# Layer norms of a graph network: 1/std over four columns and a diagonal, and edge-row sums one tick later

## Chip, cores and metric

The kernel runs on one core of a Trainium2 chip. The metric is the device time of one execution in microseconds; lower is better.

## What is computed

The reference is a two-layer graph network over 6250 nodes and 206,250 edges (sorted by target), feature width 128:

```
h = x @ W_enc.T + b_enc
for l in range(2):
    m = relu(concat(h[row], h[col]) @ Wm1[l].T + bm1[l]) @ Wm2[l].T + bm2[l]
    agg = segment_sum(m, col)
    upd = concat(h, agg) @ Wu[l].T + bu[l]
    h = layer_norm(h + upd) * gamma[l] + beta[l]
return layer_norm(x + h @ W_out.T + b_out)
```

So each node has one layer norm in layer 0 and two in layer 1.

## The kernel before

Features lie on partitions and nodes along the columns. The 6272 padded nodes are cut into 13 chunks (`CHUNK`), twelve of 508 columns and a last one of 176. A prologue (to about 667 us) encodes the nodes, splits the edges and writes tables to DRAM. Edges are of two kinds. A *dense* edge is the one that a target node has in one of 49 windows of 127 source nodes; *left-over* edges, the rest, are packed into 180 rows of three tiles of 128.

**The tick.** Each layer is one loop that every engine runs in the same order, over `P.ticks` = 325 ticks, 25 for each chunk, two source windows a tick. Nothing but semaphores ties the engines. In tick u:
- TensorE (PE) first does the dense work: six bf16 products of up to 508 columns (L692, three parts of two windows) into one of two pairs of PSUM banks. It may do so as soon as VectorE has taken tick u-2's (`t_ready`). Then, if a row is due in u, it picks the target terms of that row (L704, `pick`; it waits until VectorE has taken the row before, as there is one bank). Then it sums the row that was due `SUM_LAG` ticks before into the bank `summed` (L715, `sum_up`), for which VectorE must have added the row before (`added`). Then comes one step of the node work below.
- VectorE (DVE) adds the target term to the dense products (L1256, `with_b`), adds source and target terms of a due row (L1285), does relu and sum over windows of tick u-1 (L1269), adds the summed row that was due `ADD_LAG` ticks before to `acc` (L1297, `add_row`), makes one-hots for coming batches of four rows (L1236, L1243), and then does its step of the node work.
- ScalarE (ACT) does the relu of the due row (L916), two passes of 2032 columns that make one-hots every second tick (L905, L894), and its step.
- GpSimd (POOL) gathers source rows (L521) into eight slots, released by L1285; SyncE (SP) issues loads, among them h and x of a chunk four ticks ahead of its node work.

Rows are due (`P.tau`) eight ticks before the ticks that hold their targets, about one in 1.7 ticks, in the first ten ticks of a layer in each.

**The node work** of a chunk (`post`) begins `POST_AT` = 4 ticks after its last dense tick and has up to `POST_STEPS` steps k, one a tick, beside the dense work of the next chunk. With two banks, `post_a` and `post_b`: k=2 three fp32 products for the update (L646 to L648), k=3 and 4 `u_s` and its mean (L1183, L654), deviation (L1222), its square (L881); k=7 the average of the squares over the 128 features by a product with a 128x128 matrix of 1/128 (L657, each sum on all partitions), the root of 508 columns on ScalarE (L885), the reciprocal of them on VectorE (L1226); k=8 the multiplication (L1193) and h (L854). In layer 0, k=9 to 13 make the tables of the next layer (products L554, L560; `full` L1071, `rest` L1077, `low` L1083; copies L783, L788; stores L794 to L806). In layer 1, k=9 to 14 do the output product (L668), its `u_s` (L1210) and the second norm (L671, L674, the multiplication L1218, the store of y L877). An engine's step k waits for what the others did in theirs; a lower step number on one engine may wait for a higher one on another, since TensorE is ahead.

The order on VectorE around the row that is added:

```
if u < U:
    with_b(u)
if u in P.row_at:
    with_picked(P.row_at[u])
if 1 <= u <= U:
    relu_add(u - 1)
if u - ADD_LAG in P.row_at:
    add_row(P.row_at[u - ADD_LAG])
```

Of the kernel before, what the change touches and what calls it, by code (L numbers as in the profile page):

```python
# [4 lines left out]
WIN = 127  # L5
# [16 lines left out]
TB_SLOTS = 3  # L22
PRE_SLOTS = 4
AHEAD = 8
SUM_LAG = 3
ADD_LAG = 3
POST_AT = 4
POST_STEPS = 19
LREL_ROWS = 36
FB_WIN = 128  # L30
FB_TILES = 4
# [53 lines left out]
def build(nc, d, nodes, edges):  # L85
# [15 lines left out]
    with ctx:  # L101
# [45 lines left out]
        u_s = sb("u_s", [FEAT, CHUNK])  # L147
        dev = sb("dev", [FEAT, CHUNK])
        sq = sb("sq", [FEAT, CHUNK])
        h_new = sb("h_new", [FEAT, 2, CHUNK])  # L150
        ab_full = sb("ab_full", [128, 2, 2, 2 * FEAT])
        ab_rest = sb("ab_rest", [128, 2, 2, 2 * FEAT])
# [24 lines left out]
        with ExitStack() as counted:  # L177
# [92 lines left out]
        acc_ready, acc_cleared, agg_ready, agg_kept, upd_ready, u_ready, mean_ready, dev_ready, sq_ready, var_ready = (  # L270
            sem(n) for n in ("acc_ready", "acc_cleared", "agg_ready", "agg_kept", "upd_ready", "u_ready", "mean_ready",
                             "dev_ready", "sq_ready", "var_ready"))
        std_ready, rstd_ready, norm_ready, proj_ready, y_ready, y_stored = (
            sem(n) for n in ("std_ready", "rstd_ready", "norm_ready", "proj_ready", "y_ready", "y_stored"))
        hc_in, xc_in = sem("hc_in"), sem("xc_in")

        A_PIECE = 7
# [26 lines left out]
        def spread_cols(ap, n):  # L304

            return ap.rearrange("p (o k) -> p o k", o=1).broadcast_to([128, n, ap.shape[1]])

        def norm(layer, c, again):
            return c if layer == 0 else NC + 2 * c + again
# [237 lines left out]
        def _(pe):  # L547
# [82 lines left out]
            pe.wait_ge(late_in, LATE)  # L630
            pe.sem_inc(pro_done, 1)

            def post(layer, c, k):
                n, w = layer * NC + c, P.width(c)
                if k == 2:
                    pe.wait_ge(acc_ready, n + 1)
                    pe.wait_ge(hc_in, 32 * (n + 1))
                    if layer == 0 and c:
                        pe.wait_ge(bt_kept, NC + c)
                        pe.wait_ge(full_ready, NS + min(2 * c, NS))  # L640
                    elif layer and c:
                        pe.wait_ge(std_ready, norm(1, c, 0))
                    elif layer:
                        pe.wait_ge(bt_kept, 2 * NC)
                        pe.wait_ge(full_ready, 2 * NS)
                    mm(post_a[:, 0:w], w_m2[:, layer, :], at_chunk(acc, c), start=True, stop=False)  # L646
                    mm(post_a[:, 0:w], bm2_row[:, layer, :], deg[:, 0:w], start=False, stop=True).then_inc(agg_ready, 1)
                    mm(post_b[:, 0:w], w_uh[:, layer, :], hc[:, 0:w], start=True, stop=False)  # L648
                elif k == 4:
                    pe.wait_ge(agg_kept, n + 1)  # L650
                    mm(post_b[:, 0:w], w_ua[:, layer, :], agg_s[:, 0:w], start=False, stop=True).then_inc(upd_ready, 1)
                elif k == 5:
                    pe.wait_ge(u_ready, norm(layer, c, 0) + 1)
                    mm(post_a[:, 0:w], averager[:, :], u_s[:, 0:w], start=True, stop=True).then_inc(mean_ready, 1)  # L654
                elif k == 7:
                    pe.wait_ge(sq_ready, norm(layer, c, 0) + 1)
                    mm(post_b[:, 0:w], averager[:, :], sq[:, 0:w], start=True, stop=True).then_inc(var_ready, 1)  # L657
                elif k == 10 and layer == 0:
                    pe.wait_ge(h_ready, NC + n + 1)
                    nat(1, 2 * c, post_a)  # L660
                    if 2 * c + 1 < NS:
                        nat(1, 2 * c + 1, post_b)
                elif k == 12 and layer == 0:
                    pe.wait_ge(full_ready, NS + 2 * c + 1)
                    b_turned(1, c, post_a)
                elif k == 10:
                    pe.wait_ge(h_ready, NC + n + 1)
                    mm(post_a[:, 0:w], w_out[:, :], h_new[:, (NC + n) % 2, 0:w], start=True, stop=True).then_inc(proj_ready, 1)  # L668
                elif k == 11 and layer == 1:
                    pe.wait_ge(u_ready, norm(1, c, 1) + 1)  # L670
                    mm(post_b[:, 0:w], averager[:, :], u_s[:, 0:w], start=True, stop=True).then_inc(mean_ready, 1)  # L671
                elif k == 13 and layer == 1:
                    pe.wait_ge(sq_ready, norm(1, c, 1) + 1)
                    mm(post_a[:, 0:w], averager[:, :], sq[:, 0:w], start=True, stop=True).then_inc(var_ready, 1)  # L674

            def dense_layers():
                for layer in range(LAYERS):
# [91 lines left out]
        def _(act):  # L769
# [65 lines left out]
            def post(layer, c, k):  # L835
                n, w = layer * NC + c, P.width(c)
                if k == 1:
                    act.wait_ge(agg_ready, n + 1)
                    if layer and c:
                        act.wait_ge(y_stored, 16 * c)  # L840
                    go(agg_s[:, 0:w], post_a[:, 0:w], ACT.Copy).then_inc(agg_kept, 1)
                elif k == 4:
                    square(norm(layer, c, 0), w)
                elif k == 6:
                    root(norm(layer, c, 0), w, post_b)
                elif k == 8:
                    nn = NC + n
                    bu, gamma, beta = (cols[:, 2 + 3 * layer + j:3 + 3 * layer + j] for j in range(3))
                    act.wait_ge(norm_ready, n + 1)
                    if layer == 0:  # L850
                        act.wait_ge(h_stored[nn % 2], 16 * (nn // 2))
                    elif c < 2:
                        act.wait_ge(h_stored[nn % 2], 16 * stored_by(2 * NC, nn % 2))
                    go(h_new[:, nn % 2, 0:w], dev[:, 0:w], ACT.Identity, bias=beta, scale=gamma).then_inc(h_ready, 1)  # L854
                elif k == 9 and layer == 0:
                    store_h(1, c)
                    hi(NS + 2 * c)
                elif k == 10 and layer == 0:
                    if 2 * c + 1 < NS:
                        hi(NS + 2 * c + 1)  # L860
                    mid(NS + 2 * c)
                elif k == 11 and layer == 0:
                    if 2 * c + 1 < NS:
                        mid(NS + 2 * c + 1)
                elif k == 12 and layer == 0:
                    b_turned(1, c, post_a)
                    store_tables(1, 2 * c)
                elif k == 13 and layer == 0:
                    if 2 * c + 1 < NS:
                        store_tables(1, 2 * c + 1)  # L870
                elif k == 10:
                    square(norm(1, c, 1), w)
                elif k == 12:
                    root(norm(1, c, 1), w, post_a)
                elif k == 14 and layer == 1:
                    act.wait_ge(y_ready, c + 1)
                    act.dma_start(at_chunk(d["yT"], c), y_out[:, 0:w]).then_inc(y_stored, 16)  # L877

# [3 lines left out]

            def root(m, w, var):
                act.wait_ge(var_ready, m + 1)
                go(sq[:, 0:w], var[:, 0:w], ACT.Sqrt, bias=eps_col[:, 0:1]).then_inc(std_ready, 1)  # L885

            def dense_layers():
                for layer in range(LAYERS):
# [59 lines left out]
        def _(dve):  # L948
# [7 lines left out]


            V.memset(ones_col[:, :], 1.0)
            V.memset(averager[:, :], 1.0 / FEAT)
            V.memset(eps_col[:, :], EPS)  # L960
            V.memset(ones[:, :], 1.0)
# [213 lines left out]
            def post(layer, c, k):  # L1175
# [12 lines left out]
                    deviation(norm(layer, c, 0), w, post_a)  # L1188
                elif k == 7:
                    inverse(norm(layer, c, 0), w)  # L1190
                elif k == 8:
                    dve.wait_ge(rstd_ready, norm(layer, c, 0) + 1)
                    V.tensor_tensor(dev[:, 0:w], sq[:, 0:w], dev[:, 0:w], ALU.mult).then_inc(norm_ready, 1)  # L1193
                elif k == 9 and layer == 0:
                    full(1, NS + 2 * c, post_a)
                elif k == 10 and layer == 0:
                    if 2 * c + 1 < NS:
                        full(1, NS + 2 * c + 1, post_b)
                    rest(NS + 2 * c)
                elif k == 11 and layer == 0:  # L1200
                    if 2 * c + 1 < NS:
                        rest(NS + 2 * c + 1)
                    low(NS + 2 * c)
                elif k == 12 and layer == 0:
                    if 2 * c + 1 < NS:
                        low(NS + 2 * c + 1)
                elif k == 9:
                    dve.wait_ge(proj_ready, c + 1)
                    dve.wait_ge(xc_in, 16 * (c + 1))
                    V.scalar_tensor_tensor(u_s[:, 0:w], post_a[:, 0:w], cols[:, 1:2], xc[:, 0:w], ALU.add, ALU.add  # L1210
                                           ).then_inc(u_ready, 1)
                elif k == 10:
                    deviation(norm(1, c, 1), w, post_b)
                elif k == 13 and layer == 1:
                    inverse(norm(1, c, 1), w)
                elif k == 14 and layer == 1:
                    dve.wait_ge(rstd_ready, norm(1, c, 1) + 1)
                    V.tensor_tensor(y_out[:, 0:w], sq[:, 0:w], dev[:, 0:w], ALU.mult).then_inc(y_ready, 1)  # L1218

            def deviation(m, w, mean):  # L1220
                dve.wait_ge(mean_ready, m + 1)
# [1 line left out]

            def inverse(m, w):
                dve.wait_ge(std_ready, m + 1)
                V.reciprocal(sq[:, 0:w], sq[:, 0:w]).then_inc(rstd_ready, 1)  # L1226

            def dense_layers():
                folds = [0]
# [202 lines left out]
```

## Time and profile before

| | before |
|---|---|
| median of 3 runs (range) | 2942.82 us (2942.24 to 2944.79) |
| the profiled execution: its time / its span | 2952.22 / 2950.4 us |
| mean granted TensorE clock of the span | 0.789 |
| busiest engines | VectorE 86%, TensorE 68%, ScalarE 51%, GpSimd 44% |

The span runs from the first to the last instruction. A granted clock of 1 is 2.4 GHz; TensorE runs at that or at half of it, and a mean between the two says how the time was shared. "Idle before" is the time for which an engine had nothing to do ahead of an instruction, with what ended it. A matmul with fp32 operands shows as two records.

### The profile page before, as it was taken

The numbers are of one execution on the slowest core, as the hardware profiler recorded it, in microseconds if no ns is written. First come the engines' busy times: TensorE is split into PE (matmuls) and PEld (weight loads), VectorE is DVE, ScalarE is ACT, GpSimd is POOL, SyncE is SP. The second block draws the span as 40 slices with busy tenths as digits, with TensorE's granted clock in tenths as the row PEclk, the third lists the DMA queues.
The fourth block names the chain that finished last, engine by engine and source line by source line (L and its number), as shares of the span: only waits on it lengthen the run. The fifth ranks groups of instructions, "written<-read, shape, count | busy, mean of one in ns | idle before, by whom it ended". The sixth has DMA issues, their size and how long they took to land.

```text
span 2950.4 us, 34453 instructions
## 1 busy us (share of the span) xinstructions
PE 2004.7 (68%) x10998; PEld 1161.4 (39%) x10998; DVE 2549.5 (86%) x3278; ACT 1496.9 (51%) x1312; POOL 1284.0 (44%) x1088
## 2 busy tenths in 40 slices
PE   0038668656877777777777764777777777778776
PEld 0026557543434344433334342434344333334333
DVE  9997888878988999898889884998889889889986
ACT  0001111116766667666666654765666556666653
POOL 0000000017755666565565405765566555556520
PEclk9995555558888888888888886978978878788886
DMA  2002112126455545455444436544444444444421
GB/s 72 0 15 58 43 49 57 34 74 214 148 148 148 159 136 146 128 162 148 136 137 142 121 74 203 169 143 125 127 138 146 136 122 125 123 144 138 137 73 29
DMA packets 259297, 341.43 MB, mean 116 GB/s; under 512 B 158784, under 2 KB 190887, under 8 KB 259111
## 3 DMA queue, kind: packets, MB, share of 16 engines
q1 hardware_dynamic: 124936, 232.52, 25.2%
q0 software_dynamic: 34560, 70.85, 9.2%
q10 hardware_dynamic: 99616, 35.79, 4.6%
q8 instruction: 92, 1.51, 0.2%
q14 instruction: 93, 0.76, 0.1%
HBM read 302.47 MB, written 36.55 MB: 115 GB/s over the span
## 4 chain that ended last, share of the span: by engine, by line
DVE 43%; PE 29%; issue 17%; ACT 5%; ACTq 2%; DVEq 2%; DMA 1%; SPq 0%
DVE d_acc L1269 14%; PE ps L692 10%; DVE t_sum L1256 8%; PE ps L715 6%; DVE pre L1285 5%; PE ps L554 2%; DVE goods L1109 2%; ACT oh L905 2%; PE ps L597 2%; DVE same L1004 2%; DVE same L1005 2%; ACT tb L894 2%; PE ps L589 2%; ACTq L801 1%; DVE oh_p L1118 1%
## 5 line engine op out<-in xcount | busy, mean ns | idle before, releaser
L521 POOL DMA_INDIRECT rows<-a_table,src_ix x1080 | 1279.0, 1184 | 1549.6 <-issue 916.1
L692 PE MATMUL ps<-oh,a_win 128*128 128x508 bf16 (+1 forms) x3822 | 1077.5, 429 | 183.7 <-DVE t_sum L1256 139.3
L1256 DVE TENSOR_TENSOR t_sum<-ps,bt 128x1016 f32<-128x1016 f32 (+3 forms) x650 | 737.2, 1134 | 143.7 <-PE ps L692 123.4
L1269 DVE SCALAR_TENSOR_TENSOR d_acc<-t_sum,d_acc 128x1016 f32<-128x1016 f32 (+1 forms) x624 | 707.2, 1133 | 0.2
L692 PEld LDWEIGHTS ps<-oh,a_win 128*128 128x128 bf16 x3822 | 415.5, 118 | 708.6 <-issue 392.1
L905 ACT ACTIVATE oh<-tb,part 128x2032 bf16<-128x2032 bf16 (+3 forms) x338 | 607.1, 1797 | 23.5 <-issue 13.6
L894 ACT ACTIVATE tb<-tb,part 128x2032 bf16<-128x2032 bf16 (+3 forms) x338 | 606.6, 1796 | 19.5 <-DMA tb<-t_dram 14.9
L715 PE MATMUL ps<-oh_e,pre 128*128 128x42 f32 x2160 | 343.1, 308 | 261.3 <-DVE acc L1297 251.4
L916 ACT ACTIVATE pre<-pre 128x384 f32<-128x384 f32 x360 | 186.9, 519 | 586.8 <-DVE pre L1285 558.4
L715 PEld LDWEIGHTS ps<-oh_e,pre 128*128 128x128 f32 x2160 | 322.3, 221 | 326.4 <-ACT pre L916 263.9
L704 PE MATMUL ps<-b_win,oh_t 128*128 128x128 bf16 x1080 | 134.6, 240 | 160.5 <-DVE pre L1285 134.7
L1285 DVE TENSOR_TENSOR pre<-rows,ps 128x384 f32<-128x384 f32 x360 | 195.4, 543 | 24.3 <-PE ps L704 24.3
L589 PE MATMUL ps<-goods,oh_p 128*128 128x9 bf16 x1620 | 124.3, 203 | 134.1 <-DVE oh_s L1120 134.1
L704 PEld LDWEIGHTS ps<-b_win,oh_t 128*128 128x128 bf16 x1080 | 96.3, 109 | 291.8 <-issue 223.1
L589 PEld LDWEIGHTS ps<-goods,oh_p 128*128 128x128 bf16 x1620 | 120.6, 159 | 177.6 <-DVE oh_s L1120 141.5
L597 PE MATMUL ps<-oh_d,oh_s 128*128 128x42 bf16 x1620 | 163.5, 263 | 0.0
L1226 DVE RECIPROCAL sq<-sq 128x508 f32<-128x508 f32 (+1 forms) x39 | 123.5, 3165 | 24.6 <-ACT sq L885 24.5
L597 PEld LDWEIGHTS ps<-oh_d,oh_s 128*128 128x128 bf16 x1620 | 136.9, 151 | 0.0
L783 ACT ACTIVATE ab_parts<-ab_full 127x512 bf16<-127x512 f32 x50 | 31.3, 627 | 196.5 <-DVE ab_full L1071 150.4
L1118 DVE TENSOR_TENSOR oh_p<-rep,place 128x2304 bf16<-128x2304 bf16 x90 | 121.3, 1348 | 0.0
L818 ACT ACT_TABLE_LOAD x1 | 1.3, 1283 | 201.5 <-PE ps L612 201.5
L566 PE MATMUL ps<-ident,dup 128*128 128x128 bf16 x13 | 1.5, 310 | 143.6 <-DVE dup L1007 143.6
(148 smaller groups left out, 1598.8 us busy)
## 6 DMA issues: line engine op xcount, KB each, us to landing
tb<-t_dram SPq DMA_DIRECT2D x288, 508.0 KB, 3.8
lrel_w<-lrel_dram SPq DMA_DIRECT2D x90, 384.0 KB
rows<-a_table,src_ix POOLq DMA_INDIRECT x1080
b_win<-b_table SPq DMA_DIRECT2D x360, 31.5 KB
ap_dram<-ab_parts ACTq DMA_DIRECT2D x50, 192.0 KB
a_win<-ap_dram SPq DMA_DIRECT2D x14, 672.0 KB, 14.9
b_table<-ab_parts ACTq DMA_DIRECT2D x100, 84.0 KB
a_table<-ab_full ACTq DMA_DIRECT2D x50, 128.0 KB
```

The lines of the kernel that those rows point to most:

```text
L521: pool.indirect_dma_start(out=rows[:, n % ROW_SLOTS, t * FEAT:(t + 1) * FEAT], out_offset=None, in_=a_table[layer][:, :], in_offset=bass.I ...
L589: last = mm(pack_ps[:, k % 2, to:to + CAP_TILES * 3], oh_p[:, q, :, first_j + j], goods[:, k % 2, (r % SEG) * ROW_TILES + j, :, :].rearran ...
L597: last = mm(t_ps[:, r % 4, 0:SPAN], oh_s[:, q, :, first_j + j], oh_d[:, q, :, first_j + j], start=(j == 0), stop=(j == ROW_TILES - 1))
L692: last = mm(dense_ps[:, 2 * (uu % 2) + i, 0:w], a_win[:, s, t, :], oh[:, gg % TB_SLOTS, at:at + w], start=(t == 0), stop=(t == PARTS - 1))
L704: last = mm(picked[:, t * FEAT:(t + 1) * FEAT], oh_t[:, q, at:at + TILE], b_win[:, n % ROW_SLOTS, :], start=True, stop=True)
L715: last = mm(summed[:, 0:SPAN], pre[:, n % PRE_SLOTS, t * FEAT:(t + 1) * FEAT], oh_e[:, q, (r % BATCH) * CAP_TILES + t, :], start=(t == 0), ...
L894: go(tb[:, g % TB_SLOTS, 0:n * w], tb[:, g % TB_SLOTS, 0:n * w], ACT.Abs, bias=part[:, 4:5]).then_inc(apart_ready, 1)
L905: go(oh[:, g % TB_SLOTS, 0:n * w], tb[:, g % TB_SLOTS, 0:n * w], ACT.Relu, bias=part[:, 5:6], scale=-1.0).then_inc(oh_ready, 1)
L916: go(pre[:, n % PRE_SLOTS, :], pre[:, n % PRE_SLOTS, :], ACT.Relu).then_inc(msg_ready, 1)
L1256: V.tensor_tensor(unit_cols(t_sum[:, uu % 2, :], n, w), dense_ps[:, b:b + n, 0:w], spread_cols(at_chunk(bt, c), n), ALU.add).then_inc(t_re ...
L1269: V.scalar_tensor_tensor(d_acc[:, 0:n * w], t_sum[:, uu % 2, 0:n * w], 0.0, d_acc[:, 0:n * w], ALU.max, ALU.add).then_inc(d_ready, 1)
L1285: V.tensor_tensor(pre[:, n % PRE_SLOTS, :], rows[:, n % ROW_SLOTS, :], picked[:, 0:CAP], ALU.add).then_inc(pre_ready, 1)
```

## The change

**Norms.** TensorE now averages the squares with the nodes on partitions: the squares of 127 nodes are the stationary operand and one column of 1/128 the moving one (`var_cols`), so four products leave the variances of a chunk as 127 partitions by four columns. ScalarE takes the root and VectorE the reciprocal of these four columns. VectorE then multiplies the identity by each column into a 127 x 508 matrix that holds 1/std on the diagonal of each block, and TensorE multiplies it by a matrix of ones (`scales`, a new step), which puts each node's 1/std on all 128 partitions of PSUM. The last multiplication reads it there. The multiplication moves from step 8 to 9, the steps behind it from 9 to 13 move by one, and in layer 1 the second norm's last steps to 16 (`POST_STEPS` 20).

**Sums.** `SUM_LAG` goes from 3 to 4, while `ADD_LAG` stays 3.

The diff, cut to its core (steps that only get a number one higher are left out):

```diff
-SUM_LAG = 3
+SUM_LAG = 4
 ADD_LAG = 3
 POST_AT = 4
-POST_STEPS = 19
+POST_STEPS = 20
...
+        std = sb("std", [128, 4])
+        rstd = sb("rstd", [128, 4])
+        ones_wide = sb("ones_wide", [128, FEAT])
...
+        def blocks(w):
+            return -(-w // WIN)
...
+            def var_cols(m, w, out):
+
+                pe.wait_ge(sq_ready, m + 1)
+                for b in range(blocks(w)):
+                    last = mm(out[0:WIN, b:b + 1], sq[:, b * WIN:(b + 1) * WIN], averager[:, 0:1], start=True, stop=True)
+                last.then_inc(var_ready, 1)
+
+            def scales(m, w, out):
+
+                pe.wait_ge(diag_ready, m + 1)
+                n = blocks(w) * WIN
+                mm(out[:, 0:n], ones_wide[0:WIN, :], sq[0:WIN, 0:n], start=True, stop=True).then_inc(scale_ready, 1)
...
                         pe.wait_ge(std_ready, norm(1, c, 0))
+                        pe.wait_ge(y_ready, c)
...
                 elif k == 7:
-                    pe.wait_ge(sq_ready, norm(layer, c, 0) + 1)
-                    mm(post_b[:, 0:w], averager[:, :], sq[:, 0:w], start=True, stop=True).then_inc(var_ready, 1)
-                elif k == 10 and layer == 0:
+                    var_cols(norm(layer, c, 0), w, post_b)
+                elif k == 9:
+                    scales(norm(layer, c, 0), w, post_a)
+                elif k == 11 and layer == 0:
...
-                elif k == 13 and layer == 1:
-                    pe.wait_ge(sq_ready, norm(1, c, 1) + 1)
-                    mm(post_a[:, 0:w], averager[:, :], sq[:, 0:w], start=True, stop=True).then_inc(var_ready, 1)
+                elif k == 14 and layer == 1:
+                    var_cols(norm(1, c, 1), w, post_a)
+                elif k == 16 and layer == 1:
+                    scales(norm(1, c, 1), w, post_b)
...
-                go(sq[:, 0:w], var[:, 0:w], ACT.Sqrt, bias=eps_col[:, 0:1]).then_inc(std_ready, 1)
+                go(std[0:WIN, 0:blocks(w)], var[0:WIN, 0:blocks(w)], ACT.Sqrt, bias=eps_col[0:WIN, 0:1]).then_inc(std_ready, 1)
...
-                elif k == 8:
-                    dve.wait_ge(rstd_ready, norm(layer, c, 0) + 1)
-                    V.tensor_tensor(dev[:, 0:w], sq[:, 0:w], dev[:, 0:w], ALU.mult).then_inc(norm_ready, 1)
-                elif k == 9 and layer == 0:
+                elif k == 9:
+                    dve.wait_ge(scale_ready, norm(layer, c, 0) + 1)
+                    V.tensor_tensor(dev[:, 0:w], dev[:, 0:w], post_a[:, 0:w], ALU.mult).then_inc(norm_ready, 1)
+                elif k == 10 and layer == 0:
                     full(1, NS + 2 * c, post_a)
...
-                elif k == 13 and layer == 1:
+                elif k == 14 and layer == 1:
                     inverse(norm(1, c, 1), w)
-                elif k == 14 and layer == 1:
-                    dve.wait_ge(rstd_ready, norm(1, c, 1) + 1)
-                    V.tensor_tensor(y_out[:, 0:w], sq[:, 0:w], dev[:, 0:w], ALU.mult).then_inc(y_ready, 1)
+                elif k == 16 and layer == 1:
+                    dve.wait_ge(scale_ready, norm(1, c, 1) + 1)
+                    V.tensor_tensor(y_out[:, 0:w], dev[:, 0:w], post_b[:, 0:w], ALU.mult).then_inc(y_ready, 1)
...
                 dve.wait_ge(std_ready, m + 1)
-                V.reciprocal(sq[:, 0:w], sq[:, 0:w]).then_inc(rstd_ready, 1)
+                n = blocks(w)
+                V.reciprocal(rstd[0:WIN, 0:n], std[0:WIN, 0:n]).then_inc(rstd_ready, 1)
+                dve.wait_ge(rstd_ready, m + 1)
+                V.tensor_tensor(sq[0:WIN, 0:n * WIN].rearrange("p (b n) -> p b n", n=WIN),
+                                ident[0:WIN, 0:WIN].rearrange("p (o n) -> p o n", o=1).broadcast_to([WIN, n, WIN]),
+                                rstd[0:WIN, 0:n].rearrange("p (b o) -> p b o", o=1).broadcast_to([WIN, n, WIN]), ALU.mult
+                                ).then_inc(diag_ready, 1)
```

## Rows read from the trace of the kernel before

**Rows 1.** The page's part 1: busy us, share of the span, instructions.
```profile
PE 2004.7 (68%) x10998; PEld 1161.4 (39%) x10998; DVE 2549.5 (86%) x3278; ACT 1496.9 (51%) x1312; POOL 1284.0 (44%) x1088
```

**Rows 2.** Stretches of two layers: us, then busy us of PE, PEld, DVE, ACT, POOL; granted clock; DMA.
```profile
667.00:1690.00 1023.00, 765.00 (x3488) 403.92 (x3489) 906.15 (x1145) 678.89 (x568) 625.61 (x528) 0.84 0.50 148
...
1830.00:2860.00 1030.00, 773.92 (x3451) 397.76 (x3448) 918.01 (x1113) 660.89 (x537) 609.56 (x508) 0.83 0.45 133
```

**Rows 3.** Waits: engine, line, waited for: us in total, times, longest.
```profile
PE ps L715 <- DVE acc L1297: 251.4, 125, 6.7
...
DVE t_sum L1256 <- PE ps L692: 123.4, 66, 13.5
...
DVE sq L1226 <- ACT sq L885: 24.5, 25, 1.9
...
DVE acc L1297 <- DVE acc L1276: 3.2, 14, 0.6
```

**Rows 4.** Groups by shape: line, operation, out<-in, count | busy us, mean ns | idle before.
```profile
L1226 DVE RECIPROCAL sq<-sq 128x508 f32<-128x508 f32 x36 | 119.7, 3325 | 19.0 <-ACT sq L885 18.9
...
L1243 DVE TENSOR_TENSOR oh_e<-iota,lrel 128x504 f32<-128x504 f32 x90 | 60.8, 675 | 0.0
...
L657 PE MATMUL ps<-sq,averager 128*128 128x508 f32 x48 | 29.9, 710 | 0.0
...
L1222 DVE TENSOR_TENSOR dev<-u_s,ps 128x508 f32<-128x508 f32 x36 | 24.4, 678 | 26.1 <-PE ps L654 18.1 <-PE ps L671 8.0
...
L885 ACT ACTIVATE sq<-ps,eps_col 128x508 f32<-128x508 f32 x36 | 24.0, 668 | 7.0 <-PE ps L674 4.3 <-PE ps L657 2.7
...
L1193 DVE TENSOR_TENSOR dev<-sq,dev 128x508 f32<-128x508 f32 x24 | 16.3, 681 | 0.0
...
L1226 DVE RECIPROCAL sq<-sq 128x176 f32<-128x176 f32 x3 | 3.8, 1253 | 5.6 <-ACT sq L885 5.6
...
L831 ACT ACTIVATE lrel_o<-ps 108x128 bf16<-108x128 f32 x5 | 1.2, 275 | 51.0 <-PE ps L627 51.0
...
L1055 DVE TENSOR_SCALAR unfit<-found 128x1 f32<-128x1 f32 x1 | 0.2, 153 | 0.0
```

**Rows 5.** Groups of VectorE, layer 0, 667 to 1690 us; columns as in rows 4.
```profile
L1071 DVE TENSOR_TENSOR ab_full<-ps,bm_nat 127x512 f32<-127x512 f32 x20 | 13.7, 685 | 25.0 <-PE ps L554 25.0
```

**Rows 6.** Groups of VectorE, layer 1, 1830 to 2860 us; columns as in rows 4.
```profile
L1222 DVE TENSOR_TENSOR dev<-u_s,ps 128x508 f32<-128x508 f32 x22 | 14.9, 678 | 15.6 <-PE ps L654 8.9 <-PE ps L671 6.7
...
L1210 DVE SCALAR_TENSOR_TENSOR u_s<-ps,cols,xh 128x508 f32<-128x508 f32 x11 | 8.2, 745 | 23.8 <-PE ps L668 23.8
```

**Rows 7.** Timeline of an ordinary stretch: start us, us, engine, line, operation [idle before].
```profile
1529.98 1.22 DVE L1256 TENSOR_TENSOR t_sum<-ps,bt 128x1016 f32<-128x1016 f32 x1
...
1532.70 0.19 DVE L1297 TENSOR_TENSOR acc<-acc,ps 128x42 f32 x1
...
1533.04 0.83 PE L715 MATMUL ps<-oh_e,pre 128*128 128x42 f32 x6 [1.48 <-DVE acc L1297]
...
1533.70 1.46 PE L692 MATMUL ps<-oh,a_win 128*128 128x508 bf16 x6
...
1535.00 0.33 PE L704 MATMUL ps<-b_win,oh_t 128*128 128x128 bf16 x3
...
1535.65 0.19 DVE L1297 TENSOR_TENSOR acc<-acc,ps 128x42 f32 x1
```

**Rows 8.** Timeline behind a reciprocal; columns as in rows 7.
```profile
1500.23 3.33 DVE L1226 RECIPROCAL sq<-sq 128x508 f32<-128x508 f32 x1 [0.91 <-ACT sq L885]
...
1506.13 0.19 DVE L1297 TENSOR_TENSOR acc<-acc,ps 128x42 f32 x1
...
1506.46 1.48 PE L715 MATMUL ps<-oh_e,pre 128*128 128x42 f32 x6 [6.75 <-DVE acc L1297]
...
1507.74 2.75 PE L692 MATMUL ps<-oh,a_win 128*128 128x508 bf16 x6
...
1510.27 0.53 PE L704 MATMUL ps<-b_win,oh_t 128*128 128x128 bf16 x3
...
1512.52 0.69 DVE L1071 TENSOR_TENSOR ab_full<-ps,bm_nat 127x512 f32<-127x512 f32 x1 [2.66 <-PE ps L554]
```

More of the change, by code:

```diff
@@ L272, in build @@
                              "dev_ready", "sq_ready", "var_ready"))
-        std_ready, rstd_ready, norm_ready, proj_ready, y_ready, y_stored = (
-            sem(n) for n in ("std_ready", "rstd_ready", "norm_ready", "proj_ready", "y_ready", "y_stored"))
+        std_ready, rstd_ready, diag_ready, scale_ready, norm_ready, proj_ready, y_ready, y_stored = (
+            sem(n) for n in ("std_ready", "rstd_ready", "diag_ready", "scale_ready", "norm_ready", "proj_ready", "y_ready",
+                             "y_stored"))
         hc_in, xc_in = sem("hc_in"), sem("xc_in")
@@ L662, in post @@
                         nat(1, 2 * c + 1, post_b)
[L663 removed]
+                elif k == 13 and layer == 0:
                     pe.wait_ge(full_ready, NS + 2 * c + 1)
                     b_turned(1, c, post_a)
[L666 removed]
+                elif k == 11:
                     pe.wait_ge(h_ready, NC + n + 1)
                     mm(post_a[:, 0:w], w_out[:, :], h_new[:, (NC + n) % 2, 0:w], start=True, stop=True).then_inc(proj_ready, 1)
[L669 removed]
+                elif k == 12 and layer == 1:
                     pe.wait_ge(u_ready, norm(1, c, 1) + 1)
                     mm(post_b[:, 0:w], averager[:, :], u_s[:, 0:w], start=True, stop=True).then_inc(mean_ready, 1)
[L672 to L674 removed]
+                elif k == 14 and layer == 1:
+                    var_cols(norm(1, c, 1), w, post_a)
+                elif k == 16 and layer == 1:
+                    scales(norm(1, c, 1), w, post_b)
             def dense_layers():
@@ L854, in post @@
                     go(h_new[:, nn % 2, 0:w], dev[:, 0:w], ACT.Identity, bias=beta, scale=gamma).then_inc(h_ready, 1)
-                elif k == 9 and layer == 0:
+                elif k == 10 and layer == 0:
                     store_h(1, c)
                     hi(NS + 2 * c)
-                elif k == 10 and layer == 0:
+                elif k == 11 and layer == 0:
                     if 2 * c + 1 < NS:
@@ L861, in post @@
                     mid(NS + 2 * c)
-                elif k == 11 and layer == 0:
+                elif k == 12 and layer == 0:
                     if 2 * c + 1 < NS:
                         mid(NS + 2 * c + 1)
-                elif k == 12 and layer == 0:
+                elif k == 13 and layer == 0:
                     b_turned(1, c, post_a)
                     store_tables(1, 2 * c)
-                elif k == 13 and layer == 0:
+                elif k == 14 and layer == 0:
                     if 2 * c + 1 < NS:
                         store_tables(1, 2 * c + 1)
-                elif k == 10:
+                elif k == 11:
                     square(norm(1, c, 1), w)
-                elif k == 12:
+                elif k == 13:
                     root(norm(1, c, 1), w, post_a)
-                elif k == 14 and layer == 1:
+                elif k == 16 and layer == 1:
                     act.wait_ge(y_ready, c + 1)
@@ L958, in _ @@
             V.memset(ones_col[:, :], 1.0)
+            V.memset(ones_wide[:, :], 1.0)
             V.memset(averager[:, :], 1.0 / FEAT)
@@ L1190, in post @@
                     inverse(norm(layer, c, 0), w)
-                elif k == 8:
-                    dve.wait_ge(rstd_ready, norm(layer, c, 0) + 1)
-                    V.tensor_tensor(dev[:, 0:w], sq[:, 0:w], dev[:, 0:w], ALU.mult).then_inc(norm_ready, 1)
-                elif k == 9 and layer == 0:
+                elif k == 9:
+                    dve.wait_ge(scale_ready, norm(layer, c, 0) + 1)
+                    V.tensor_tensor(dev[:, 0:w], dev[:, 0:w], post_a[:, 0:w], ALU.mult).then_inc(norm_ready, 1)
+                elif k == 10 and layer == 0:
                     full(1, NS + 2 * c, post_a)
-                elif k == 10 and layer == 0:
+                elif k == 11 and layer == 0:
                     if 2 * c + 1 < NS:
@@ L1199, in post @@
                     rest(NS + 2 * c)
-                elif k == 11 and layer == 0:
+                elif k == 12 and layer == 0:
                     if 2 * c + 1 < NS:
@@ L1203, in post @@
                     low(NS + 2 * c)
-                elif k == 12 and layer == 0:
+                elif k == 13 and layer == 0:
                     if 2 * c + 1 < NS:
                         low(NS + 2 * c + 1)
-                elif k == 9:
+                elif k == 10:
                     dve.wait_ge(proj_ready, c + 1)
@@ L1211, in post @@
                                            ).then_inc(u_ready, 1)
-                elif k == 10:
+                elif k == 11:
                     deviation(norm(1, c, 1), w, post_b)
-                elif k == 13 and layer == 1:
+                elif k == 14 and layer == 1:
                     inverse(norm(1, c, 1), w)
-                elif k == 14 and layer == 1:
-                    dve.wait_ge(rstd_ready, norm(1, c, 1) + 1)
-                    V.tensor_tensor(y_out[:, 0:w], sq[:, 0:w], dev[:, 0:w], ALU.mult).then_inc(y_ready, 1)
+                elif k == 16 and layer == 1:
+                    dve.wait_ge(scale_ready, norm(1, c, 1) + 1)
+                    V.tensor_tensor(y_out[:, 0:w], dev[:, 0:w], post_b[:, 0:w], ALU.mult).then_inc(y_ready, 1)
             def deviation(m, w, mean):
```

## The prediction

> **What bounds the kernel now.** I read the share of each engine first: VectorE (DVE) is busy for 2549.5 of 2950.4 us, TensorE (PE) for 2004.7 [rows 1]. Then the stretches: in the main part of each layer VectorE works 906 of 1023 and 918 of 1030 us, 89%, at a granted TensorE clock of 0.84 and 0.83, so TensorE is at its lower level (1.2 of 2.4 GHz) for about a third of the time [rows 2]. VectorE bounds, and what it idles there, 229 us, is what waits can still give or take. Third the waits: TensorE waits 251.4 us for VectorE's addition of a row of left-over edges (L1297) before it may sum the next row (L715), and VectorE waits 123.4 us for dense products (L1256) [rows 3]. The first wait costs time only where it makes the products late. Last the timeline, for how far ahead TensorE is.
>
> In an ordinary tick the wait of TensorE is harmless: it sat 1.48 us until an addition, summed the row in 0.83, did its six products in 1.46, and all were done before VectorE wanted them [rows 7]. Around a reciprocal it is not. TensorE had nothing to do for 6.75 us until the addition at 1506.13, the row's sum then took 1.48 and the products 2.75 us, twice their time, and VectorE waited 2.66 us at L1071 for the products of step 10 that came behind [rows 8].
>
> **Part one: the norms, VectorE.** Removed: 36 reciprocals of 508 columns, 119.7 us, and 3 of 176, 3.8 us [rows 4]; together 123.5. Added per norm:
> - A reciprocal of 4 columns. It isn't in the trace. From the two sizes one column costs (3325-1253)/332 = 6.24 ns and the rest 155 ns, so 0.18 us (bounds: 0.15, the one-column L1055, and 1.25, the narrow reciprocal) [rows 4]. 39 x 0.18 = 7.0.
> - A wait of VectorE for its own result: L1297 behind L1276 sat 3.2 us in 14 [rows 3], 0.23 each; I take 0.2, so 7.8 (0 to 9). The diagonal is queued behind it, and all of VectorE.
> - The diagonal, 508 columns with both inputs spread. L1243 spreads both in the same way over 504 columns: 675 ns [rows 4]. 36 x 0.68, and 3 x 0.42 for 254 columns, 25.7 (bounds: 0.6 and 1.2 us each).
> The multiplication now takes its factor from PSUM. L1193 does it from SBUF in 681 ns, L1222 with a PSUM input takes 678 [rows 4]: nothing. The Trainium skill ("VectorE: DVE Perf Modes", the section on the TRN2 errata) says that a PSUM source costs 62 cycles more than one in SBUF, which would be an estimate of 39 x 65 ns = 2.5 us; these two rows don't show it, and the sum goes by the rows. The memset is 0.2.
> Sum: -123.5 + 7.0 + 7.8 + 25.7 + 0.2 = **-82.8 us** of VectorE, all of it in the engine's own order and so on the path wherever VectorE bounds.
>
> **Part one: ScalarE, TensorE, and the moved steps.** The root shrinks from 668 ns to that of 4 columns, near the 275 ns of L831, the smallest copy on ScalarE [rows 4]: 0.4 less, straight off the wait at L1226, 24.5 us in 25 [rows 3]: **-10** (0 to -24). One averaging product (two records of 710 ns, overlapping) gives way to four with one column; six of L715's small ones take 0.83 us, so eight records take about 1.1: no change. The product with the diagonal is new, about as long as L657's, some 1.1 us at the high clock and 2 at the low, 43 us or more in all. I cost it at nothing: it is queued at step 9, the diagonal was made at the end of step 7, and VectorE needs it at the end of step 9, so about two ticks of nearly 3 us lie between; behind it waits only the dense work of step 10. Without that cover it costs its 43 us. The wait for y of the chunk before is met ten ticks earlier: nothing.
> The steps behind move by one or two ticks with all they issue: store of h, two sets of six table stores per chunk on ScalarE's queue, the store of y. The tables are read when the next layer begins and y's buffer 10 ticks later; SP's loads of h and x wait for the last u, now step 10, and come at step 21. All fit into the 25 ticks of a chunk. POOL's gathers wait for VectorE's L1285, which comes sooner. The last chunk's steps run alone, after the dense work; there the narrow reciprocal's 1.25 us gives way to about as much of small operations and a matmul. Nothing, +-1 us for each of 3 norms.
>
> **Waits that go.** The stall in rows 8 comes once per chunk: L1071 25.0 us in layer 0 [rows 5] and L1210 23.8 in layer 1 [rows 6], 48.8. With 2.3 us less on VectorE and no wait for the addition, TensorE starts its step-10 (now 11) work near two us sooner and likelier at the high clock. What is late next is the product itself, about 1.1 us, behind the row's sum: I keep a third, **-32** (0 to -49). L1222 waits for the mean behind the same sums, 15.6 us in layer 1 [rows 6] and less in layer 0: **-10** (0 to -20).
>
> **Part two: the sum one tick later.** ADD_LAG stays 3 while SUM_LAG becomes 4, so VectorE's addition in tick u needs a sum that TensorE does in its tick u+1, behind that tick's products and pick. This wait is new (no row shows L1297 waiting for TensorE). Behind it stand the next L1256, the one-hots and all norm steps; TensorE's products two ticks on, ScalarE's relu and POOL's gathers wait for those. In rows 7 the products of u+1 could start when L1256 of u-1 ends, 1531.2. At the high clock 1.30 for them, 0.17 pick, 0.83 sum: done at 1533.5, and the addition stands at 1535.65: 2 us in hand. At the low clock (rows 8's 2.75, 0.5, 1.48) it is 1535.9: even, or 0.2 late. A second low tick adds TensorE's backlog. From start to start it needs 2.53 us for the products and 1.28 for a sum [rows 8], with 0.5 for a pick and 360 rows in 650 ticks (0.55 a tick) 2.53 + 0.55 x 1.78 = 3.5 us a tick; VectorE takes 2.95 from addition to addition [rows 7]. So a wait of 0 to 0.8 for a third of 360 rows; 120 x 0.45 = **+54** (0 to 96). At step 2 three long products go ahead of the next tick's: VectorE stalls there today already at L1256, and where a row is due (0.55 x 24 = 13 times) sum and pick, 1.0 us, now come on top: **+13** (0 to 26). But a VectorE held at the addition no longer waits at L1256, whose stalls on TensorE are 123.4 us [rows 3]; a fifth of them, as most arise outside such ticks: **-24** (0 to -48).
>
> **Sum.** -82.8 - 10 - 32 - 10 + 54 + 13 - 24 = -91.8 us. The profiled execution took 2952.2 (span 2950.4 and 1.8 around it), 9.4 above the median of 2942.8; the difference is applied to the median: **2851 us**. Differences under 0.2% (6 us) can't be told from none here.
>
> **Rivals.**
> 1. *The waits nearly all go.* TensorE is no longer held, stays at the high clock, and the new wait hardly appears. For it: 2 us in hand in rows 7. Against: a third of the time at the low level, which one more matmul per norm won't end. -82.8 - 24 - 49 - 20 + 13 = -163: 2780. Chance 0.2.
> 2. *Half is handed back.* The new wait at its bound of 0.8 x 120 and 13, the step-10 stalls nearly kept (-15): -82.8 - 10 - 15 + 109 - 24 = -23: 2920 (with the stalls of step 10 gone as forecast, 2903). For it: lead at the low clock is nil. Chance 0.16.
> 3. *Slower: TensorE sets the pace at the low clock.* Place: the addition L1297. Today a late tick is absorbed, since VectorE wants only the products, a tick later; with the sum wanted at once a low tick costs the whole 0.6 us between TensorE's and VectorE's tick. A third of 650 ticks x 0.6 = 130, and 13, against 93 gained: +50, about 2993. It decides when more than 80 of those 130 us are exposed. Against it: a low spell also has ticks without a row, in which TensorE catches up. Chance 0.08.
> That the change doesn't do what it says I rule out but for the unknown prices: the reciprocal would have to cost its upper bound of 1.25 us for 42 us of the gain to go.
>
> **How the numbers follow.** Forecast 0.56, its own range 2815 to 2890 by the terms' bounds. Rivals 1 and 2 are taken into the range for the most part, rival 3 is left out: 2780 to 2925. Faster: 0.56 + 0.2 + nearly all of rival 2 = 0.90; the border of rivals 2 and 3 gives 0.03 for no difference; slower 0.07.
>
> **What would show it.** VectorE's busy time near 2467 us; no L1226 of 3.3 us, in its place a short one and a diagonal near 0.68; a new wait of L1297 for L715, under 100 us in all, most of it at the low clock and at step 2; TensorE's wait for L1297 near nothing; L1071 and L1210 with less than half their waits; granted clock in the layers at least 0.83. Wrong would be: a wait at L1297 above 150 us (rival 3), a diagonal well above 0.7, or VectorE waiting for the product with the diagonal.

## The result and the profile after

The changed kernel takes 2723.66 us (2720.87 to 2727.38, 4 runs) against 2942.53 beside it: 0.9257 of the time (95% interval 0.9241 to 0.9273), 219 us less. The forecast was 2851 with a range of 2780 to 2925: the way was right, the gain was more than twice what was forecast, and the time lies 56 us below the range. The profiled execution took 2727.38 us, its span is 2725.5.

The page's part 1, and the stretches of the two layers that answer to rows 2 (us; busy us of PE, PEld, DVE, ACT, POOL; granted clock; DMA share and GB/s):

```profile
PE 1897.5 (70%) x11298; PEld 1150.7 (42%) x11298; DVE 2458.1 (90%) x3318; ACT 1482.5 (54%) x1312; POOL 1306.0 (48%) x1088
```
```profile
667.00:1580.00 913.00, 703.66 (x3507) 388.57 (x3508) 859.48 (x1131) 662.33 (x558) 629.34 (x520) 0.90 0.55 163
...
1715.00:2640.00 925.00, 718.59 (x3641) 394.15 (x3642) 868.52 (x1141) 657.07 (x540) 634.88 (x525) 0.92 0.52 154
```

VectorE works 91.4 us less than in [rows 1], as forecast. But it also idles less: 2725.5 - 2458.1 = 267 us in place of 401. In the layers its idle time is 54 + 56 us where it was 229 [rows 2]. The granted clock rose from 0.84 and 0.83 to 0.90 and 0.92.

The waits that answer to rows 3 (L1327 is the addition, L1286 the first operation on the products, L738 the row's sum, L715 the products, L1251 the short reciprocal, L1207 and L1246 `u_s` and the deviation):

```profile
PE ps L715 <- DVE t_sum L1286: 214.7, 250, 2.9
...
DVE acc L1327 <- PE ps L738: 60.3, 44, 6.2
...
DVE t_sum L1286 <- PE ps L715: 26.4, 10, 13.5
...
PE ps L738 <- DVE acc L1327: 9.7, 27, 1.6
...
DVE rstd L1251 <- ACT std L908: 9.6, 13, 1.8
...
DVE u_s L1207 <- PE ps L672: 8.2, 6, 3.5
...
DVE dev L1246 <- PE ps L675: 3.5, 6, 1.0
...
DVE dev L1246 <- PE ps L693: 2.0, 4, 1.0
```

Four more waits of the kernel before, to compare:

```profile
PE ps L692 <- DVE t_sum L1256: 139.3, 138, 4.0
...
DVE u_s L1183 <- PE ps L651: 23.5, 24, 3.5
...
DVE dev L1222 <- PE ps L654: 20.0, 10, 3.5
...
DVE dev L1222 <- PE ps L671: 9.0, 7, 2.5
```

TensorE hardly waits for the addition any more (9.7 us for 251.4). It waits more for VectorE to take products (214.7 us for 139.3), which is a wait ahead of a tick's work and not in its middle. VectorE's wait for products fell by 97 us, while the new wait at the addition is 60.

The groups by shape that answer to rows 4:

```profile
L651 PE MATMUL ps<-sq,ones_wide 127*128 127x508 f32 x72 | 45.9, 724 | 7.5 <-DVE sq L1253 7.2
L644 PE MATMUL ps<-averager,sq 128*127 128x1 f32 x300 | 45.9, 273 | 4.3 <-ACT sq L904 4.3
...
L1253 DVE TENSOR_TENSOR sq<-ident,rstd 127x508 f32<-127x508 bf16 x36 | 24.9, 690 | 1.2
...
L1217 DVE TENSOR_TENSOR dev<-dev,ps 128x508 f32<-128x508 f32 x24 | 16.2, 674 | 0.0
...
L908 ACT ACTIVATE std<-ps,eps_col 127x4 f32<-127x4 f32 x36 | 8.8, 246 | 2.6 <-PE ps L644 2.6
...
L1251 DVE RECIPROCAL rstd<-std 127x4 f32<-127x4 f32 x36 | 6.2, 172 | 4.3 <-ACT std L908 4.3
```

The prices of the new operations are near their forecast: reciprocal 172 ns (forecast 180), diagonal 690 (680), root 246 (275, so 11% less). VectorE has no wait ahead of L1217, so the product with the diagonal (L651) is covered, as forecast. VectorE's wait for its own reciprocal is the idle time before L1253: 1.2 us in 36, not 0.2 each.

The stalls of step 10 that answer to rows 5 and 6, in the stretches above:

```profile
L1095 DVE TENSOR_TENSOR ab_full<-ps,bm_nat 127x512 f32<-127x512 f32 x20 | 13.6, 681 | 0.3 <-PE ps L561 0.3
```
```profile
L1246 DVE TENSOR_TENSOR dev<-u_s,ps 128x508 f32<-128x508 f32 x21 | 14.2, 676 | 1.2 <-PE ps L675 0.6 <-PE ps L693 0.6
...
L1234 DVE SCALAR_TENSOR_TENSOR u_s<-ps,cols,xh 128x508 f32<-128x508 f32 x11 | 8.1, 738 | 1.6 <-PE ps L690 1.6
```

### The profile page after: what moved, and what is told of

The parts are those of the page before. It is cut to its first block, busy times and chain, and to the rows that moved or that the text cites. A ratio compares the mean times of both kernels' runs of the same rounds, so it can differ in the third digit from the quotient of the medians.

```text
span 2725.5 us, 35105 instructions
## 1 busy us (share of the span) xinstructions
PE 1897.5 (70%) x11298; PEld 1150.7 (42%) x11298; DVE 2458.1 (90%) x3318; ACT 1482.5 (54%) x1312; POOL 1306.0 (48%) x1088
## 4 chain that ended last, share of the span: by engine, by line
DVE 46%; PE 30%; issue 16%; ACT 2%; ACTq 2%; DMA 2%; DVEq 1%; SPq 0%
DVE d_acc L1299 12%; PE ps L715 11%; DVE t_sum L1286 11%; PE ps L738 5%; DVE pre L1315 5%; DVE goods L1133 2%; PE ps L604 2%; DVE same L1029 2%; DVE same L1028 2%; PE ps L561 2%; ACTq L824 2%; PE ps L596 2%; PE ps L727 2%; DMA b_win<-b_table 1%; DVE oh_p L1142 1%
## 5 line engine op out<-in xcount | busy, mean ns | idle before, releaser
L528 POOL DMA_INDIRECT rows<-a_table,src_ix x1080 | 1300.9, 1205 | 1322.5 <-issue 918.5
L715 PE MATMUL ps<-oh,a_win 128*128 128x508 bf16 (+1 forms) x3822 | 986.3, 398 | 258.7 <-DVE t_sum L1286 214.7
L1286 DVE TENSOR_TENSOR t_sum<-ps,bt 128x1016 f32<-128x1016 f32 (+3 forms) x650 | 738.6, 1136 | 45.0 <-PE ps L715 26.4
L715 PEld LDWEIGHTS ps<-oh,a_win 128*128 128x128 bf16 x3822 | 373.4, 108 | 726.2 <-issue 286.5
L939 ACT ACTIVATE pre<-pre 128x384 f32<-128x384 f32 x360 | 187.1, 520 | 488.6 <-DVE pre L1315 480.6
L738 PEld LDWEIGHTS ps<-oh_e,pre 128*128 128x128 f32 x2160 | 316.7, 210 | 57.7 <-issue 31.6
L738 PE MATMUL ps<-oh_e,pre 128*128 128x42 f32 x2160 | 311.1, 291 | 12.1 <-DVE acc L1327 9.7
L727 PE MATMUL ps<-b_win,oh_t 128*128 128x128 bf16 x1080 | 126.7, 230 | 208.3 <-DVE pre L1315 181.6
L727 PEld LDWEIGHTS ps<-b_win,oh_t 128*128 128x128 bf16 x1080 | 86.8, 101 | 325.6 <-issue 245.1
L1315 DVE TENSOR_TENSOR pre<-rows,ps 128x384 f32<-128x384 f32 x360 | 195.4, 543 | 25.1 <-PE ps L727 25.1
L1327 DVE TENSOR_TENSOR acc<-acc,ps 128x42 f32 x360 | 69.1, 192 | 66.6 <-PE ps L738 60.3
```

Source lines behind the costliest of these rows:

```text
L528: pool.indirect_dma_start(out=rows[:, n % ROW_SLOTS, t * FEAT:(t + 1) * FEAT], out_offset=None, in_=a_table[layer][:, :], in_offset=bass.I ...
L715: last = mm(dense_ps[:, 2 * (uu % 2) + i, 0:w], a_win[:, s, t, :], oh[:, gg % TB_SLOTS, at:at + w], start=(t == 0), stop=(t == PARTS - 1))
L727: last = mm(picked[:, t * FEAT:(t + 1) * FEAT], oh_t[:, q, at:at + TILE], b_win[:, n % ROW_SLOTS, :], start=True, stop=True)
L738: last = mm(summed[:, 0:SPAN], pre[:, n % PRE_SLOTS, t * FEAT:(t + 1) * FEAT], oh_e[:, q, (r % BATCH) * CAP_TILES + t, :], start=(t == 0), ...
L939: go(pre[:, n % PRE_SLOTS, :], pre[:, n % PRE_SLOTS, :], ACT.Relu).then_inc(msg_ready, 1)
L1286: V.tensor_tensor(unit_cols(t_sum[:, uu % 2, :], n, w), dense_ps[:, b:b + n, 0:w], spread_cols(at_chunk(bt, c), n), ALU.add).then_inc(t_re ...
```

## The experiments

**Which part gave it.** The change is two changes; each was run alone, beside the kernel before. TensorE standing at a row's sum until VectorE has added the row before is called the hold from here on.

```diff
-SUM_LAG = 4
+SUM_LAG = 3
```


> The change with SUM_LAG back at 3: the new norms alone. Theory H (TensorE, held at the sum of a row until VectorE has added the row before, is what made the products late; the later sum removes that, on its own): the norms give the 91 us of VectorE and about 25 us of waits, so near 2825 us, with VectorE's waits at its first addition (dense products) still 80 us or more and TensorE's wait for the addition still 150 us or more. Theory R (the 3.3 us reciprocals made both the hold and the low clock; without them nothing is left to remove): 2760 us or less, TensorE's wait for the addition below 80 us.

Measured: 2831.6 us, 0.9618 (0.9581 to 0.9655) of the kernel before beside it (2947.7). Its waits:

```profile
PE ps L738 <- DVE acc L1327: 231.3, 125, 4.3
...
DVE t_sum L1286 <- PE ps L715: 131.4, 79, 13.7
```

The hold of TensorE (231 us) and VectorE's wait for products (131) are near those of rows 3 (251 and 123), although no reciprocal of 3.3 us is left. Theory R falls.

The later sum alone, in the kernel before:
```diff
-SUM_LAG = 3
+SUM_LAG = 4
```


> The kernel before with SUM_LAG 4: the later sum alone, old norms and reciprocals. Theory H: the hold goes, VectorE's waits fall by some 100 us although the addition now waits for the sum (60 us or so): near 2835 us, granted clock up by 0.03 or more. Theory R: the reciprocals stay, so the low clock stays and the new wait is paid in full: 2900 us or more, granted clock as before. The recorded prediction, by its own terms (new wait 67, at most 24 of the old waits and part of 42 given back): 2940 to 2965 us.

Measured: 2844.3 us, 0.9653 (0.9613 to 0.9692); line numbers are those of before:

```profile
DVE acc L1297 <- PE ps L715: 41.6, 37, 5.0
DVE t_sum L1256 <- PE ps L692: 30.6, 8, 13.5
DVE ab_full L1071 <- PE ps L554: 25.7, 25, 2.7
...
DVE u_s L1210 <- PE ps L668: 19.9, 12, 2.9
...
DVE u_s L1183 <- PE ps L651: 8.5, 7, 3.5
```

So the later sum, which the forecast's own terms made a loss, gains 103 us by itself. The norms gain 116, and 116 + 103 = 219 is the whole change: within the intervals the two gains add up. With the reciprocals still there, L1256's wait falls from 123.4 to 30.6 and the new one costs 41.6.

**How the hold costs time.** A stretch of the kernel before without any reciprocal, at steps 0 to 3 (timeline: start us, us, engine, line [idle before]; then two parts of it, columns as in rows 2):

```profile
1198.98 1.22 DVE L1256 TENSOR_TENSOR t_sum<-ps,bt 128x1016 f32<-128x1016 f32 x1
1199.13 1.48 PE L715 MATMUL ps<-oh_e,pre 128*128 128x42 f32 x6 [3.02 <-DVE acc L1297]
...
1200.40 2.75 PE L692 MATMUL ps<-oh,a_win 128*128 128x508 bf16 x6
...
1203.19 1.22 DVE L1256 TENSOR_TENSOR t_sum<-ps,bt 128x1016 f32<-128x1016 f32 x1 [1.17 <-PE ps L692]
...
1203.26 2.33 PE L692 MATMUL ps<-oh,a_win 128*128 128x508 bf16 x6
...
1210.75 1.22 DVE L1256 TENSOR_TENSOR t_sum<-ps,bt 128x1016 f32<-128x1016 f32 x1 [1.74 <-PE ps L692]
```
```profile
1194.00:1200.00 6.00, 2.79 (x16) 1.76 (x15) 6.00 (x8) 5.67 (x4) 4.77 (x4) 0.85 0.70 213
1200.00:1206.00 6.00, 6.00 (x25) 3.05 (x26) 4.83 (x7) 2.59 (x3) 2.75 (x3) 0.58 0.44 143
```

TensorE stands 3.02 us at a sum with the next products queued behind it. Released at 1199.1, it works at the lower level (the sum takes 1.48 us, and 0.83 in the next view) and has the sum and six products to do before VectorE's next tick; VectorE waits 1.17 us for them. TensorE then runs without a gap into the three long products of step 2, and VectorE waits again, 1.74. How much of that second stall comes from the hold isn't shown, as the long products stand there too. The ticks of steps 1 and 2 with the later sum alone, and VectorE's addition at step 2:

```profile
1172.62 1.46 PE L692 MATMUL ps<-oh,a_win 128*128 128x508 bf16 x6 [0.65 <-DVE t_sum L1256]
...
1174.41 0.83 PE L715 MATMUL ps<-oh_e,pre 128*128 128x42 f32 x6 [0.16 <-DVE acc L1297]
...
1175.62 1.45 PE L692 MATMUL ps<-oh,a_win 128*128 128x508 bf16 x6 [0.38 <-DVE t_sum L1256]
...
1187.62 0.20 DVE L1297 TENSOR_TENSOR acc<-acc,ps 128x42 f32 x1 [4.70 <-PE ps L715]
```

The products are done at the high level, ahead of time. At step 2 of this chunk the new wait then takes 4.7 us (its longest is 5.0), more than the 1.17 + 1.74 before, so this one place gains nothing; such cases are in the 41.6 us, and the gain is that of all chunks.

**Is it the clock?** The first product of each window was done twice, the extra one overwritten, in the kernel before and in the changed one:
```diff
                             at = (s % GROUP_S) * w
+                            mm(dense_ps[:, 2 * (uu % 2) + i, 0:w], a_win[:, s, 0, :], oh[:, gg % TB_SLOTS, at:at + w],
+                               start=True, stop=True)
                             for t in range(PARTS):
```


> The kernel before with the first product of each window done twice (8 dense matmuls a tick in place of 6, the extra ones overwritten; some 0.43 us of TensorE a tick at the high clock, 280 us in all). If the low clock by itself is the cause (theory C: more activity keeps the clock high, and products at the high clock are in time even with the hold): granted clock 0.9 or more and a time at or below 2900 us. If the hold is the cause (H): the extra work lies behind the hold and makes the products later still: 2960 us or more, at whatever clock.

> The changed kernel with the first product of each window done twice, as in e5. H: TensorE is no longer held and has room of about a microsecond a tick, so the extra work is mostly covered: no more than 40 us slower than 2724, the clock up. If TensorE already sets the pace in the changed kernel: 100 us or more slower. The difference between what the extra work costs here and in e5 is what the hold costs.

Measured: in the kernel before 2951.4 us, 1.0011 (0.9991 to 1.0030), the span's clock 0.846 in place of 0.789; in the changed one 2717.9, 0.9230 (0.9196 to 0.9264, which overlaps the changed kernel's own), clock 0.892 in place of 0.845. Both theories missed on the first: C asked for a gain and a clock of 0.9, H for a loss. In the changed kernel the extra work cost nothing, as H had it. The wait in the kernel before with the extra products:

```profile
DVE t_sum L1258 <- PE ps L694: 134.0, 70, 14.3
```

TensorE does a third more dense products in 17% more busy time (1259 us for 1077) as the clock rises, its hold stays (220 us), and products come as late as before (134 us for 123). The run adds work and clock at once, so it doesn't tell the clock from the hold by itself; the pair 2/2 and 3/2 below does.

**Distance or lateness?** Written as SUM_LAG/ADD_LAG, the kernel before is 3/3 and the changed one 4/3. In the changed kernel, the addition a tick later too (4/4):
```diff
-ADD_LAG = 3
+ADD_LAG = 4
```


> The changed kernel with ADD_LAG 4 as well: sum and addition both a tick later, so that the sum is again one tick of TensorE ahead of nothing, as with 3 and 3. Theory H (what helps is the distance of one tick between SUM_LAG and ADD_LAG, which gives TensorE room before it must wait for the addition of the row before): the hold is back, near 2830 us as with the norms alone, TensorE's wait for the addition 200 us or more, VectorE's first wait again the dense products. Theory L (what helps is the later sum itself, which finds ScalarE's relu done): 2724 us or less, as VectorE's new wait goes too.

Measured: 2783.7 us, 0.9444 (0.9422 to 0.9466). Theory L falls. The hold is back, as H had it, and 4/4 is 60 us slower than 4/3; but H's time, 2830, was missed: 48 us of another kind lie between 3/3 with the new norms (2832) and 4/4. Its waits:

```profile
DVE t_sum L1286 <- PE ps L715: 99.3, 67, 13.9
...
PE ps L738 <- DVE acc L1327: 257.0, 123, 4.2
```

Two runs asked where the 48 come from. The node work a tick sooner, at 3/3:
```diff
-SUM_LAG = 4
+SUM_LAG = 3
-POST_AT = 4
+POST_AT = 3
```


> The norms alone (SUM_LAG 3, ADD_LAG 3) with the node work begun a tick sooner (POST_AT 3), so that sums and additions stand to the steps of the node work as they do with 4 and 4. It tells where the 48 us between the norms alone (2832) and 4 and 4 (2784) come from. If from where the held sums fall against the steps (theory P): near 2784. If from the sum being further from its pick and relu (theory L): near 2832.

Measured: 2842.8 us, 0.9627 (0.9583 to 0.9671): theory P falls. Then both at 2:
```diff
-SUM_LAG = 4
-ADD_LAG = 3
+SUM_LAG = 2
+ADD_LAG = 2
```


> The norms with SUM_LAG and ADD_LAG both 2. Rows come 1 or 2 ticks apart; a sum is held where the row before was due one tick before (45 times a layer in the middle chunks). With 3 and 3, in 44 of these 45 VectorE has another row's L1285 ahead of the addition that is waited for, and TensorE's pick in that stretch still lies behind the hold; with 2 and 2 or 4 and 4 the addition stands without it and the pick comes ahead of the hold (44 of 45). If that is where the 48 us between 2832 and 2784 come from (theory Q): near 2784 here too. If a later sum is better as such (theory L): 2832 or more, with TensorE waiting for ScalarE's relu at the sum.

Measured: 2777.9 us, 0.9428 (0.9413 to 0.9444): near theory Q's 2784, and L falls. That what a hold costs hangs on which other row's work stands ahead of the awaited addition fits these runs; no run changed that order alone. Its waits:

```profile
PE ps L738 <- DVE acc L1327: 216.8, 129, 3.6
...
DVE t_sum L1286 <- PE ps L715: 105.9, 64, 13.5
```

And the distance of one, both a tick sooner than in the changed kernel (3/2):
```diff
-SUM_LAG = 4
-ADD_LAG = 3
+SUM_LAG = 3
+ADD_LAG = 2
```


> The norms with SUM_LAG 3 and ADD_LAG 2: the same distance of one tick as in the changed kernel, both a tick sooner. H: the hold is gone as with 4 and 3, near 2724; as the sum of a closely following row then has no pick ahead of it and its addition has a L1285 ahead, VectorE's wait at the addition is shorter than 60 us: 2695 to 2724. L: later is better, 2740 or more, the wait for ScalarE's relu in its place.

Measured: 2766.0 us, 0.9387 (0.9372 to 0.9403), 42 us behind 4/3. H has the hold right and missed the time (2695 to 2724). L's time (2740 or more) came, but not its reason: no wait of the sum for ScalarE's relu (L939) shows.

```profile
DVE acc L1327 <- PE ps L738: 58.8, 74, 2.8
DVE t_sum L1286 <- PE ps L715: 49.2, 17, 13.5
...
PE ps L738 <- DVE acc L1327: 0.9, 2, 0.5
```

VectorE waits at the addition 74 times, not 44, but no longer in all (58.8 us for 60.3). What it loses against 4/3 is above all at the products, 49.2 us for 26.4. The due ticks offer a reason for the count: of 160 rows in the middle chunks of a layer, 44 have at 3/2 a pick ahead of their sum that itself waits for VectorE's L1315 in the tick of the addition, and none at 4/3. That fits the 30 further waits of two layers only in part (it would allow 88). Why the products come later than at 4/3 stays open.

The pair 2/2 and 3/2 differs in SUM_LAG alone and has about the same granted clock, 0.830 and 0.833. With the hold VectorE waits 105.9 us for products, without it 49.2: the lateness goes with the hold and not with the clock of the span. The time gains only 12 us, as the new wait of 58.8 us at the addition takes nearly all of it back; from 3/3 with the new norms, 3/2 gains 66 us and 4/3 108.

**Can the new wait be saved?** The sum first in TensorE's tick:
```diff
+                        if u - SUM_LAG in P.row_at:
+                            sum_up(P.row_at[u - SUM_LAG])
                         if u < U:
                             dense(u)
                         if u in P.row_at:
                             pick(P.row_at[u])
-                        if u - SUM_LAG in P.row_at:
-                            sum_up(P.row_at[u - SUM_LAG])
```


> The changed kernel with the sum of a row (still SUM_LAG 4) put first in TensorE's tick, ahead of the dense products: VectorE's addition then needn't wait for the next tick's products, but TensorE meets the addition of the row before again, by one stretch of dense work sooner. H: the hold is partly back, and it stands ahead of the dense products, so VectorE's wait moves from the addition to the products: slower than 2724, 2760 to 2850 us. If the new wait at the addition (60 us) were a price that can simply be saved: 2665 to 2700 us.

Measured: 2745.9 us, 0.9321 (0.9297 to 0.9346), 22 us slower than the change: H's direction, by less than its 36 or more. The wait moved from the addition to the products, and the hold is back:

```profile
DVE t_sum L1286 <- PE ps L715: 84.0, 73, 14.2
...
DVE acc L1327 <- PE ps L738: 13.2, 10, 3.6
```
```profile
PE ps L738 <- DVE acc L1327: 184.8, 109, 4.0
```

The third product of step 2 moved to step 3:
```diff
                     mm(post_a[:, 0:w], bm2_row[:, layer, :], deg[:, 0:w], start=False, stop=True).then_inc(agg_ready, 1)
+                elif k == 3:
                     mm(post_b[:, 0:w], w_uh[:, layer, :], hc[:, 0:w], start=True, stop=False)
                 elif k == 4:
```


> The changed kernel with the third fp32 product of step 2 moved to step 3, so that 2 in place of 3 us stand ahead of the products and the sum that VectorE waits for at step 2. If that queue is what the wait of about 1.0 us at step 2 consists of (24 times): it goes, 2695 to 2710 us. If the time comes back in step 3 or 4, where the product of the aggregate then waits behind it: 2720 to 2730 us.

Measured: 2710.7 us, 0.9194 (0.9172 to 0.9217): ahead of the changed kernel (0.9241 to 0.9273), and with the next run the fastest here. It lies between the two expectations, at the edge of the first. A part came back where the second expectation put it, at `u_s` of step 3:

```profile
DVE acc L1328 <- PE ps L739: 36.5, 38, 3.5
...
DVE u_s L1208 <- PE ps L673: 16.3, 10, 3.5
```

The wait at the addition fell from 60.3 to 36.5 us; that at `u_s` rose from 8.2 to 16.3. With the extra products besides:

> The kernel with step 2 split, and the first product of each window done twice besides. If the clock still costs the split kernel something (granted 0.86): clock 0.9, and a few us below 2711, 2695 to 2708. If not, the extra work shows where TensorE is late: 2711 to 2725.

Measured: 2712.7 us, 0.9186 (0.9157 to 0.9215), the same time, at a clock of 0.883 in place of 0.860, as the second expectation had it. Raising the clock in this way gains nothing more.

Not tried: a second place for the sum, which should end the hold without the distance. All eight banks of the kernel's `ps` are in use, so it needs another layout.

## Why the prediction was wrong

- **Part one, VectorE**: right. -82.8 with a wait of 7.8 in it, so 90.6 of busy time; measured 91.4. That wait itself was mis-sized: 1.2 us. The multiplication from PSUM takes 674 ns against 681 from SBUF [rows 4]. The surcharge that the Trainium skill ("VectorE: DVE Perf Modes", the section on the TRN2 errata) gives for a PSUM source doesn't show: the measurement decides.
- **Part one, waits**: right in sum. The norms alone gave 116 us, where the forecast's terms for them are 93 and a part of the 42 shared with part two. L1226's wait fell by 15 in place of 10.
- **The new wait** at the addition: right in sum, in part by luck. Forecast 54 + 13 = 67, measured 60.3, and 41.6 with the old norms. It was 44 waits and not some 130: the 10 at step 2 took 28.6 us (forecast 13), the other 34 took 31.7 (forecast 54).
- **The step that failed** is the credit against it, "a fifth of them, as most arise outside such ticks", put at -24 us. Measured it is -97, beyond its bound of -48: L1256's wait fell by 97 us (93 with the later sum alone). The stalls behind it fell by more than their terms too: L1071 and L1210 by 47 in place of 32, L1222 by 23 in place of 10 (29.0 to 5.5 over all shapes), L1183, which had no term, by 15. The sum as measured: -91 - 15 - 47 - 23 - 15 + 60 - 97 = -228, against 225 us of span.
- **Why it failed**: the text called the wait of TensorE harmless in an ordinary tick on one sample, rows 7, where the hold was 1.48 us at the high level, and tied the harm to the reciprocal. The run without reciprocals still has 231 us of hold and 131 us of late products. P.tau has 58 rows a layer due one tick behind another; 116 in two layers, and rows 3 counts 125 holds. 73 of the 125 are longer than that sample, their mean is 251.4 / 125 = 2.0 us, and what is queued behind them reaches VectorE later, a tick later in the stretch followed above, under the name of the products.
- **The rivals**: rival 1 (2780) was nearest, and still 56 us too slow. It was right that TensorE is no longer held and that the clock rises (0.90 and 0.92 in the layers), but it gave the credit at most 24 us and let the new wait hardly appear, and the clock isn't where the gain lies: at about one clock, the late products went with the hold (2/2 and 3/2). Rival 3's place, the addition, is where the new wait lies, at well under its price.

## What to carry to other kernels

A wait of an engine that doesn't bound is harmless only if everything queued behind it has room at its longest, not in a sample: take the count and the mean from the waits and follow one of the long ones until the bounding engine has caught it. Where two engines hand a buffer back and forth in written-out order, the distance between their lags says which of them is held: TensorE's wait for the addition was 231, 257 and 217 us at 3/3, 4/4 and 2/2, and 10 and 1 us at 4/3 and 3/2. What a tick of distance gains hangs on the lags as well, here from 12 us (2/2 to 3/2) to 108 (3/3 to 4/3), since the other engine now waits instead: try the neighbours. Run the halves of a double change alone.

## What was not expected of the hardware

Added TensorE work was free in both kernels: a third more dense products, and 1.0011 and 0.9230 against 0.9257 in time, as the granted clock rose from 0.789 to 0.846 and from 0.845 to 0.892. That activity brings the clock up is what the Trainium skill says ("TensorE: Matmul & The Clock Gate", part 1), and the trace agrees; here it paid for the activity and for nothing else. Waiting for its own semaphore cost VectorE 1.2 us in 36 where a short result was followed at once by its reader, 0.03 each, against 0.23 behind L1276 [rows 3].
